# A macaron block of two gated FFNs around decayed linear attention: a reordering of the steps of all engines, with the second x tile loaded ahead of a weight

### Which function is being tuned?

```python
def ffn(x):                      # mu_r, mu_k: per-channel token shift
    xr = mu_r * x + (1 - mu_r) * x_prev
    xk = mu_k * x + (1 - mu_k) * x_prev
    r = sigmoid(xr @ W_r.T)
    k = xk @ W_k.T
    return r * (square(relu(k)) @ W_v.T)

def attention(x):                # phi(u) = elu(u) + 1
    q, k, v = phi(x @ W_Q.T), phi(x @ W_K.T), x @ W_V.T
    S = g * S + outer(k_t, v_t)  # for every token t and head; g = sigmoid(decay_log)
    z = g * z + k_t
    out_t = (S q_t) / (z . q_t + 1e-6)
    return (out * sigmoid(x @ W_g.T + b)) @ W_O.T

x = x + 0.5 * ffn(layernorm(x))
x = x + attention(layernorm(x))
x = x + 0.5 * ffn(layernorm(x))
```

### What was edited?

The five order strings are written anew: no step is added or dropped on TensorE, but some splits of low parts move between VectorE and GpSimd. The load of x tile 1 is issued before that of the weight `fr` instead of after it. On TensorE the attention steps of a chunk are spread: `v:3` comes before `across:1`, `v:4` stands between `scores:3` and `across:2`, `k:6` between `within:3` and `across:3`, and so on. The code of the steps is untouched.

```diff
--- before.py
+++ after.py
@@ -32,58 +32,57 @@
 
 PE_ORDER = """
 warm:12 turn:0 warm:8 ffn_k:0a ffn_k:0b warm:7 turn:1 ffn_r:0 ffn_v:0a ffn_v:0b turn:2 ffn_k:1 ffn_r:1 ffn_v:1
-b_turn:0 turn:3 ffn_k:2 q:0 q:1 g:0 g:1 k:0 k:1 ffn_r:2 ffn_k:3 ffn_v:2 scores:0 v:0 ffn_r:3 k:2 g:2 q:2 k:3 state:0
-within:0 scores:1 across:0 g:3 ffn_v:3 q:3 v:1 v:2 v:3 state:1 within:1 scores:2 across:1 q:4 k:4 k:5 state:2 within:2
-scores:3 across:2 v:4 q:5 project:0 q:6 state:3 within:3 scores:4 across:3 k:6 project:1 g:4 state:4 within:4 k:7 v:5
-v:6 across:4 state:5 scores:5 q:7 project:2 turn:4 project:3 within:5 g:5 across:5 scores:6 state:6 v:7 within:6
-scores:7 across:6 turn:5 g:6 g:7 project:4 state:7 within:7 y_turn:6 across:7 project:5 ffn_r:4 y_turn:7 ffn_k:4
-project:6 turn:6 project:7 ffn_k:5 ffn_r:5 ffn_v:4 turn:7 ffn_v:5 ffn_k:6 ffn_r:6 ffn_k:7a ffn_k:7b ffn_v:6 ffn_r:7
-ffn_v:7a ffn_v:7b
+b_turn:0 turn:3 ffn_k:2 q:0 g:0 g:1 q:1 ffn_r:2 k:0 k:1 ffn_r:3 ffn_v:2 ffn_k:3 scores:0 v:0 q:2 k:2 g:2 g:3 k:3
+state:0 within:0 scores:1 across:0 ffn_v:3 q:3 v:1 v:2 state:1 scores:2 within:1 v:3 across:1 q:4 k:4 k:5 state:2
+within:2 scores:3 v:4 across:2 q:5 project:0 q:6 state:3 within:3 k:6 across:3 scores:4 project:1 g:4 within:4 state:4
+scores:5 k:7 v:5 v:6 state:5 across:4 q:7 project:2 turn:4 project:3 within:5 g:5 across:5 scores:6 v:7 state:6
+within:6 scores:7 across:6 turn:5 g:6 g:7 project:4 state:7 within:7 y_turn:6 across:7 project:5 ffn_k:4 y_turn:7
+project:6 ffn_r:4 project:7 turn:6 ffn_k:5 ffn_r:5 ffn_v:4 turn:7 ffn_k:6 ffn_v:5 ffn_r:6 ffn_k:7a ffn_k:7b ffn_v:6
+ffn_r:7 ffn_v:7a ffn_v:7b
 """
 ACT_ORDER = """
-rests:0 w_high:fk decays:0 prev_k:0 w_high:fr turned:0 w_high:fv relu:0a prev_r:0 relu:0b norm:1 square:0b
-mix_r_high:0 turned:1 prev_k:1 prev_r:1 ffn_gate:0 w_high:q w_high:k mix_r_high:1 turned:2 relu:1 prev_k:2 square:1
-prev_r:2 b_norm:0 mix_k_high:2 ffn_gate:1 x_high:0 turned:3 w_high:g prev_k:3 prev_r:3 q_neg:0 relu:2 q_exp:0 square:2
-mix_r_high:2 q_neg:1 square_high:2 q_exp:1 gates:0 gates:1 k_neg:0 mix_k_high:3 k_exp:0 w_high:v k_neg:1 k_exp:1
-relu:3 mix_r_high:3 square:3 ffn_gate:2 x_high:1 w_high:o values:0 ffn_gate:3 k_neg:2 k_exp:2 gates:2 square_high:3
-q_neg:2 q_exp:2 k_neg:3 k_exp:3 b_norm:2 gates:3 q_neg:3 q_exp:3 values:1 x_high:2 values:2 b_norm:3 values:3 y_high:0
-q_neg:4 q_exp:4 k_neg:4 k_exp:4 x_high:3 k_neg:5 k_exp:5 q_neg:5 q_exp:5 values:4 y_high:1 q_neg:6 q_exp:6 k_neg:6
-k_exp:6 gates:4 y_high:2 k_neg:7 k_exp:7 values:5 values:6 norm:4 y_high:3 q_neg:7 q_exp:7 turned:4 prev_k:4 prev_r:4
-gates:5 norm:5 values:7 mix_r_high:4 y_high:4 turned:5 prev_k:5 prev_r:5 gates:6 gates:7 y_high:5 mix_r_high:5
-mix_k_high:4 mix_k_high:5 y_high:6 y_high:7a ffn_gate:4 y_high:7b relu:4 square:4 turned:6 square_high:4 prev_k:6
-prev_r:6 relu:5 mix_k_high:6 square:5 square_high:5 mix_r_high:6 ffn_gate:5 turned:7 prev_k:7 prev_r:7 mix_k_high:7a
-relu:6 mix_k_high:7b square:6 square_high:6 relu:7a mix_r_high:7a mix_r_high:7b ffn_gate:6 relu:7b square_high:7a
+w_high:fk rests:0 prev_k:0 w_high:fr decays:0 turned:0 prev_r:0 relu:0a norm:1 mix_r_high:0 relu:0b turned:1 square:0b
+prev_k:1 prev_r:1 ffn_gate:0 w_high:k mix_r_high:1 turned:2 w_high:q relu:1 prev_k:2 square:1 ffn_gate:1 prev_r:2
+b_norm:0 mix_k_high:2 w_high:g x_high:0 turned:3 prev_k:3 prev_r:3 q_neg:0 relu:2 q_exp:0 square:2 mix_r_high:2
+gates:0 gates:1 q_neg:1 mix_r_high:3 q_exp:1 w_high:fv square_high:2 ffn_gate:2 k_neg:0 mix_k_high:3 k_exp:0 w_high:v
+k_neg:1 k_exp:1 x_high:1 ffn_gate:3 w_high:o relu:3 square:3 values:0 q_neg:2 square_high:3 q_exp:2 k_neg:2 k_exp:2
+gates:2 b_norm:2 gates:3 k_neg:3 k_exp:3 q_neg:3 q_exp:3 values:1 x_high:2 values:2 values:3 b_norm:3 q_neg:4 q_exp:4
+k_neg:4 k_exp:4 k_neg:5 k_exp:5 y_high:0 x_high:3 q_neg:5 q_exp:5 values:4 q_neg:6 y_high:1 q_exp:6 k_neg:6 k_exp:6
+gates:4 y_high:2 k_neg:7 k_exp:7 values:5 values:6 y_high:3 norm:4 q_neg:7 q_exp:7 turned:4 prev_k:4 prev_r:4
+mix_k_high:4 gates:5 values:7 norm:5 mix_r_high:4 turned:5 y_high:4 prev_k:5 prev_r:5 gates:6 gates:7 y_high:5
+y_high:6 mix_r_high:5 mix_k_high:5 relu:4 y_high:7a y_high:7b square:4 ffn_gate:4 square_high:4 turned:6 prev_k:6
+prev_r:6 relu:5 mix_k_high:6 square:5 ffn_gate:5 square_high:5 turned:7 mix_r_high:6 prev_k:7 prev_r:7 mix_k_high:7a
+mix_k_high:7b relu:6 square:6 square_high:6 mix_r_high:7a relu:7a relu:7b ffn_gate:6 mix_r_high:7b square_high:7a
 square_high:7b ffn_gate:7
 """
 DVE_ORDER = """
-stats:0a stats:0b moments:0 norm:0a norm:0b mix_k:0a mix_k:0b stats:1 moments:1 square:0a stats:2 moments:2 mix_r:0a
-mix_r:0b gammas:0 w_low:fv mix_r_low:0 norm:2 mix_k:1 mix_r:1 ffn_out:0a ffn_out:0b stats:3 residual:0b moments:3
-b_stats:0a b_stats:0b b_moments:0 mix_r_low:1 norm:3 mix_k:2 mix_r:2 ffn_out:1 residual:1 first_low:0 b_stats:1
-mix_k:3 mix_r:3 mask:0 b_moments:1 q_phi:0 w_low:k b_norm:1 q_phi:1 b_flip:1 mask:1 mix_r_low:2 k_phi:0 square_low:2
-k_flip:0 k_phi:1 k_flip:1 ffn_out:2 x_low:1 residual:2 b_stats:2 b_moments:2 w_low:o powers:0 k_phi:2 masked:0
-k_decay:0 q_phi:2 s_add:0 k_phi:3 s_add:1 b_flip:2 outputs:0 k_flip:2 ffn_out:3 y_flip:0 k_flip:3 b_stats:3
-b_moments:3 q_phi:3 q_decay:2 masked:1 s_add:2 b_flip:3 s_add:3 gated:0 outputs:1 y_flip:1 masked:2 q_phi:4 k_phi:4
-s_add:4 k_flip:4 s_add:5 k_phi:5 outputs:2 k_flip:5 masked:3 x_low:3 q_phi:5 gated:1 y_flip:2 s_add:6 b_residual:0
-q_decay:5 q_phi:6 s_add:7 outputs:3 masked:4 k_phi:6 b_residual:1 y_flip:3 gated:2 s_add:8 stats:4 s_add:9 k_decay:5
-moments:4 k_phi:7 k_flip:6 k_flip:7 gated:3 s_add:10 outputs:4 s_add:11 y_flip:4 q_phi:7 masked:5 b_residual:2
-b_residual:3 mix_k:4 stats:5 mix_r:4 moments:5 outputs:5 s_add:12 masked:6 y_flip:5 gated:4 s_add:13 outputs:6
-masked:7 mix_k:5 mix_r:5 gated:5 s_add:14 b_residual:4 y_low:5 gated:6 outputs:7 b_residual:5 stats:6 moments:6
-gated:7a gated:7b mix_r_low:5 norm:6 y_low:7a y_low:7b b_residual:6 mix_k_low:5 stats:7a b_residual:7 stats:7b mix_k:6
-moments:7 mix_r:6 norm:7a norm:7b square_low:5 mix_k_low:6 ffn_out:4 mix_r_low:6 mix_k:7a mix_k:7b mix_r:7a mix_r:7b
-ffn_out:5 mix_k_low:7b residual:5 square_low:6 square:7a mix_r_low:7b square:7b ffn_out:6 square_low:7b residual:6
-ffn_out:7a residual:7a ffn_out:7b residual:7b
+stats:0a stats:0b moments:0 norm:0a norm:0b w_low:fk stats:1 mix_k:0a mix_k:0b moments:1 stats:2 mix_r:0a mix_r:0b
+moments:2 square:0a w_low:fr mix_r_low:0 norm:2 mix_k:1 mix_r:1 ffn_out:0a ffn_out:0b stats:3 moments:3 mix_r_low:1
+residual:0b b_stats:0a b_stats:0b b_moments:0 gammas:0 norm:3 mix_k:2 mix_r:2 ffn_out:1 mix_k_low:2 residual:1
+first_low:0 b_stats:1 mix_k:3 mix_r:3 b_moments:1 mask:0 q_phi:0 b_norm:1 mix_r_low:2 w_low:k b_flip:1 mask:1 w_low:fv
+q_phi:1 mix_r_low:3 square_low:2 k_phi:0 k_flip:0 k_phi:1 k_flip:1 ffn_out:2 residual:2 b_stats:2 b_moments:2 powers:0
+w_low:o q_decay:0 square_low:3 q_phi:2 masked:0 k_phi:2 k_flip:2 s_add:0 b_flip:2 k_phi:3 s_add:1 outputs:0 ffn_out:3
+k_flip:3 y_flip:0 q_phi:3 masked:1 b_stats:3 s_add:2 q_decay:3 b_moments:3 s_add:3 x_low:2 outputs:1 masked:2 b_flip:3
+q_phi:4 gated:0 k_phi:4 s_add:4 y_flip:1 s_add:5 k_phi:5 k_flip:4 k_flip:5 masked:3 outputs:2 q_phi:5 gated:1
+b_residual:0 y_flip:2 s_add:6 s_add:7 q_phi:6 k_phi:6 masked:4 outputs:3 b_residual:1 y_flip:3 gated:2 k_decay:5
+s_add:8 stats:4 s_add:9 k_flip:6 k_phi:7 moments:4 k_flip:7 s_add:10 gated:3 outputs:4 s_add:11 y_flip:4 b_residual:2
+masked:5 q_phi:7 b_residual:3 mix_k:4 stats:5 mix_r:4 moments:5 outputs:5 masked:6 gated:4 s_add:12 y_flip:5 masked:7
+s_add:13 outputs:6 mix_k:5 mix_r:5 gated:5 s_add:14 b_residual:4 y_low:5 gated:6 outputs:7 b_residual:5 stats:6
+moments:6 gated:7a gated:7b y_low:7a b_residual:6 y_low:7b norm:6 mix_k_low:5 mix_r_low:5 b_residual:7 stats:7a
+stats:7b square_low:4 moments:7 mix_k:6 mix_r:6 norm:7a norm:7b mix_k_low:6 ffn_out:4 square_low:5 mix_k:7a mix_k:7b
+mix_r:7a mix_k_low:7a mix_r:7b ffn_out:5 residual:5 square_low:6 square:7a mix_r_low:7a square:7b mix_r_low:7b
+square_low:7a ffn_out:6 residual:6 ffn_out:7a residual:7a ffn_out:7b residual:7b
 """
 POOL_ORDER = """
-rstd:0 w_low:fr rstd:1 w_low:fk rstd:2 residual:0a rstd:3 b_rstd:0 w_low:q mix_k_low:2 w_low:g b_rstd:1 mix_k_low:3
-w_low:v mix_r_low:3 b_rstd:2 q_decay:0 q_decay:1 s_decay:1 square_low:3 s_decay:2 residual:3 k_decay:1 b_rstd:3
-x_low:2 s_decay:3 k_decay:2 s_decay:4 q_decay:3 s_decay:5 k_decay:3 q_decay:4 y_low:0 s_decay:6 s_decay:7 y_low:1
-k_decay:4 q_decay:6 s_decay:8 s_decay:9 rstd:4 s_decay:10 y_low:2 s_decay:11 y_low:3 q_decay:7 k_decay:6 s_decay:12
-rstd:5 s_decay:13 s_decay:14 mix_r_low:4 y_low:4 k_decay:7 mix_k_low:4 y_low:6 rstd:6 square_low:4 rstd:7 residual:4
-mix_k_low:7a mix_r_low:7a square_low:7a
+rstd:0 rstd:1 rstd:2 residual:0a rstd:3 b_rstd:0 w_low:q w_low:g b_rstd:1 mix_k_low:3 w_low:v x_low:1 b_rstd:2
+q_decay:1 k_decay:0 q_decay:2 s_decay:1 s_decay:2 k_decay:1 residual:3 s_decay:3 b_rstd:3 k_decay:2 s_decay:4
```

(7 more changed lines are left out.)

### Where does the old version spend its time?

The page is one execution under the profiler, slowest core; times in us unless marked ns, Lnnn a source line. Parts: engine busy times, 40 slices in busy tenths (PEclk is TensorE's granted clock), DMA queues, the critical chain, the costliest instruction groups (busy, mean ns, idle before and its releaser), DMA issues.

```text
span 136.7 us, 4738 instructions; the slowest of 8 cores (134.8 to 136.7 us)
## 1 busy us (share of the span) xinstructions
PE 128.0 (94%) x1794; PEld 119.7 (88%) x1794; DVE 109.8 (80%) x252; ACT 96.7 (71%) x197; POOL 72.3 (53%) x105
## 2 busy tenths in 40 slices
PE   6698998999999999999899599999999999999990
PEld 6696876999989999889899499889989999999990
DVE  0559996899879679959798747799897899889883
ACT  3279999999896972896708223696659765899940
POOL 5249078660864862967291850466757463335320
PEclk9999999999999999999999959999999999999999
DMA  4999910000314002262405210306301100000304
GB/s 106 213 309 312 330 43 5 0 0 5 77 27 126 7 5 61 73 167 50 112 8 133 77 30 2 82 0 142 93 5 43 43 5 0 0 0 7 131 23 153
DMA packets 10678, 10.27 MB, mean 75 GB/s; under 512 B 1312, under 2 KB 9248, under 8 KB 10656
## 3 DMA queue, kind: packets, MB, share of 16 engines
q1 hardware_dynamic: 10368, 9.84, 26.1%
q10 hardware_dynamic: 288, 0.14, 0.4%
HBM read 4.47 MB, written 1.05 MB: 40 GB/s over the span
## 4 chain that ended last, share of the span: by engine, by line
PE 83%; ACT 6%; issue 3%; DVE 3%; DMA 2%; POOL 1%; ACTq 0%; DVEq 0%; POOLq 0%
PE ring L996 64%; PE ps_num L1170 4%; PE ring L1192 3%; PE ps_num L1142 3%; PE ring L1032 3%; PE ps_qk L1132 3%; DMA X<-x 2%; PE ring L1061 1%; PE ring L1076 1%; ACT xn_b L573 1%; ACT mix_r L624 1%; ACT ksq L644 1%; PE ring L1201 1%; DVE fout L850 1%; ACT mix_k L626 1%
## 5 line engine op out<-in xcount | busy, mean ns | idle before, releaser
L542 POOL TENSOR_TENSOR Sd<-S,power 128x260 f32<-128x260 f32 x14 | 8.7, 625 | 16.1 <-DVE S L917 16.1
L784 DVE BATCH_NORM_STATS2 bn<-X 128x6 f32<-128x256 f32 x24 | 9.0, 413 | 2.8 <-DMA X<-x 2.7
L531 POOL TENSOR_TENSOR rs<-ve,m_half 128x2 f32<-128x2 f32 x12 | 9.4, 787 | 3.3 <-DVE ve L794 2.3
L704 ACT ACTIVATE gate<-ring,half_b 128x256 f32<-128x256 f32 x16 | 6.5, 473 | 5.0 <-PE ring L996 5.0
L687 ACT ACTIVATE ex_k<-ring 128x512 f32<-128x512 f32 x8 | 4.8, 596 | 7.2 <-PE ring L996 7.2
L687 ACT ACTIVATE ex_q<-ring 128x512 f32<-128x512 f32 x8 | 4.8, 596 | 6.1 <-PE ring L996 6.0
L1020 PE MATMUL ps_num<-blank 128*128 128x128 f32 x54 | 8.0, 312 | 1.1 <-DVE blank L740 1.1
L878 DVE SCALAR_TENSOR_TENSOR phi_k<-ring,ex_k 128x512 f32<-128x512 f32 x8 | 5.5, 684 | 4.3 <-ACT ex_k L691 4.1
L892 DVE STREAM_TRANSPOSE raw_<-phi_k 128x512 f32<-128x512 f32 x8 | 8.8, 1110 | 0.0
L1020 PEld LDWEIGHTS ps_num<-blank 128*128 128x128 f32 x54 | 7.7, 227 | 1.1 <-DVE blank L740 1.1
L725 ACT ACTIVATE yh<-yg 128x512 fp32r<-128x512 f32 (+1 forms) x9 | 5.2, 582 | 4.9 <-DVE yg L963 3.9
(11 more groups left out here) (154 smaller groups left out, 454.9 us busy)
## 6 DMA issues: line engine op xcount, KB each, us to landing
kt<-raw_ SPq DMA_DIRECT2D x16, 128.0 KB, 2.6
yt<-raw_ SPq DMA_DIRECT2D x24, 64.0 KB, 2.1
out<-X SPq DMA_DIRECT2D x8, 128.0 KB, 1.8
X<-x SPq DMA_DIRECT2D x3, 256.0 KB, 7.0
xn_f<-xn_f SPq DMA_DIRECT2D x12, 64.0 KB, 2.1
phi_k<-w_k SPq DMA_DIRECT2D x1, 512.0 KB, 7.9
phi_q<-w_q SPq DMA_DIRECT2D x1, 512.0 KB, 9.0
qd<-w_v SPq DMA_DIRECT2D x1, 512.0 KB, 9.8
```

Source lines behind the costliest of these rows:

```text
L531: pool.tensor_tensor(rs[:, at_, :], ve[:, at_, :], m_half[:, :], ALU.pow).then_inc(s_rstd[key], 1)
L542: pool.tensor_tensor(Sd[:, :, :], S[n % STATES][:, :, :], power[:, :, HALF:HALF + 1].to_broadcast((P, PT, V1)), ALU.mult).then_inc(s_Sd, 1)
L784: last = dve.bn_stats(bn[:, at_, z, :], X[:, Z * g + z, :])
```

### How fast was the old version?

| | |
|---|---|
| time, median of 3 runs | 138.83 us (138.69 to 139.17) |
| the profiled execution's own time | 138.54 us |
| its span, slowest core (core 7) | 136.7 us; the others 134.8 to 136.5 us |
| busy share | PE 94%, PEld 88%, DVE 80%, ACT 71%, POOL 53% |
| chain that ended last | PE 83%, ACT 6%, issue 3%, DVE 3%, DMA 2%, POOL 1% |
| PE idle before an instruction with nothing to wait for ("issue") | 2.0 us in 2 gaps, the longer 1.6 us |
| PE's other waits | 1.1, 1.0, 0.5, 0.3, 0.2, 0.2 and 0.2 us, all before 24 us |
| ACT busy, 10 to 20 and 20 to 30 us | 9.81 and 10.00 us |
| DVE busy, 60 to 70 and 70 to 80 us | 8.58 and 8.59 us |
| ACT copy of w_fv into its high part | 0.62 us, starts at 9.48 us |
| x tile loads, 256 KB each | median 7.0 us from issue to landing; w_fk 4.3, w_fr 5.5, w_fv 6.3 us |

### What was expected?

TensorE was taken to bound the kernel after the opening, and ScalarE's chain up to the second norm to bound the opening. The sum: 138.8 - 1.6 - 0.4 - 0.5 = 136.3 us, range 134.9 to 138.2.

### What happened to the run time?

The edit saved 1.4% of the run time.

The changed kernel takes 136.94 us (136.7 to 137.64, 4 runs); the kernel before, timed beside it, takes 139.0 us (138.69 to 139.34, 4 runs). The ratio is 0.9859, with a 95% interval from 0.9815 to 0.9904: faster by 1.4%, clear of the noise.

What follows compares the result with a forecast made beforehand.

Steps and rivals of the forecast that it cites:

- the gap inside `across:3`: TensorE's 1.65 us stop in the fourth attention run, taken for late instructions; most of 2.0 us should go, 1.6 counted.
- the other gap: TensorE's second gap after 23.4 us, 0.35 us long, counted with the 1.65 us one in the 2.0 us.
- built up over four runs: In attention on TensorE: the shortage of instructions was said to build up over four runs of tiny matmuls.
- such waits: TensorE's waits for masked scores or state sums, which may take back part of the gain; left to the range.
- The opening: ScalarE's chain up to the second norm: tile 1's norm about 0.7 us earlier, filling ScalarE's small gaps; 0.4 us counted.
- The clock: Core 7's half clock just after the gap, about 1.6 us in all; part may go with the gap, 0.5 us counted.

### Why was the prediction right, and where only by its sum?

**Main cause.** The kernel before lost 1.65 us on every core in the middle of the fourth run of small attention matmuls, since its next 16 KB of instructions came late: on core 7 their read began at 75.44 us, and TensorE ran out at 76.1 us and resumed at 78.03 us. On some cores the clock then fell to half. Moving the one projection `k:6` into that run, with all else as it was, took the kernel from 139.12 to 136.26 us. The read began no sooner (75.28 us), but TensorE needed it only at 77.8 us. Taking `k:6` out of that run in the changed kernel brought a stop of 0.8 to 1.4 us back, with 1.5 us of waits for VectorE beside it, and 140.4 us. The full change gave 136.94 against 139.0.

**The gap.** The prediction took the gap inside `across:3`, the last step of the fourth run, where TensorE waited for no engine, for late instructions, and counted 1.6 us for its removal. The cause holds. With 26 more instructions put among the warm-up matmuls of the opening the gap opened 13 matmuls sooner, with 64 more it left the fourth run for the third, and always at instruction 1977 or 1720 of TensorE's stream. In the changed kernel 0.1 to 0.4 us of it are left. But the prediction also took the other gap, of 0.35 us before `across:2`, for the same thing, built up over four runs. That step was wrong: this was a wait for data, as the timeline of the kernel before shows (core 7):

```profile
67.11 0.43 DVE L917 TENSOR_TENSOR S<-Sd,ring 128x260 f32<-128x260 f32 x1 [0.55 <-PE ring L1192]
...
67.61 0.59 PEld L1170 LDWEIGHTS ps_num<-S,qd 64*64 64x64 f32 x32 [0.46 <-issue]
```

VectorE's state sum ends at 67.11 + 0.43 = 67.54 us, and TensorE, which needs it, loads its weights at 67.61. With 26 and with 64 more instructions ahead this wait of 0.35 us stayed ahead of `across:2`, where the other moved. Nothing builds up over the runs; what counts is where a block of instructions ends.

**What came back.** On a core without a dip the 1.65 us hardly show: median span 135.1 us before and 134.6 after, 0.5 less. Core 0's stretch from the second norm's first transpose to the last matmul went from 108.13 to 107.57 us, where the two gaps had been 2.0 us. So 1.4 came back there. The change of TensorE between small runs and other steps costs: a three-pass step takes 1.42 us between others, 1.51 beside a run, 1.60 between two, and there are 30 such changes in place of 24, worth some 0.5 us, an estimate that no run tested by itself. Another 0.7 us are waits: on core 0, 0.1 us ahead of `scores:4`, 0.2 ahead of `turn:5`, 0.1 ahead of `state:7` and 0.2 ahead of `across:7`. Some 0.2 us stay unaccounted for. The one ahead of `across:7` is for a state sum again, though the profile calls it issue (timeline of the kernel after, core 7; 106.97 + 0.42 = 107.39):

```profile
106.97 0.42 DVE L916 TENSOR_TENSOR S<-Sd,ring 128x260 f32<-128x260 f32 x1
...
107.45 0.59 PEld L1169 LDWEIGHTS ps_num<-S,qd 64*64 64x64 f32 x32 [0.50 <-issue]
```

The prediction named such waits but took nothing off for them. With `k:6` alone moved, there are only 26 changes, core 0's stretch is 106.60 us, 1.53 less than before and nearly the whole gap, and the median span is 134.2 us.

**The opening.** The prediction counted 0.4 us for statistics of tile 1 in VectorE's idle time and an earlier norm on ScalarE. It got 0.0: from the first transpose to that of the second norm it took 17.00 us before and 16.96 after, and up to 17.46 on other cores. The norm of tile 1 did start 0.7 us sooner relative to the first transpose, but ScalarE was 97% to 100% busy from 10 to 30 us, before and after, with nearly the same work, so a step done early only changed places with another. That term failed. Loading tile 1 early was worth about 1 us only to the new order, which with the old load took 138.0 us; in the kernel before nothing waited for that tile.

**The clock.** The prediction gave 0.5 us for a part of the dip. It was the largest part: on core 7 the clock stood at half for 3.41 us, from 2.7 us after the gap had begun.

Windows view of the kernel before, core 7, the gap, the dip, and after it:

```profile
76.30:78.00 1.70, 0.08 (x4) 0.00 (x0) 1.48 (x3) 0.00 (x0) 1.70 (x3) 1.00 0.18 46
79.06:82.47 3.41, 3.41 (x18) 3.41 (x17) 1.42 (x4) 1.23 (x2) 1.56 (x2) 0.50 0.09 22
82.50:90.00 7.50, 7.50 (x102) 6.46 (x104) 6.10 (x13) 3.86 (x9) 2.53 (x7) 1.00 0.14 38
```

The third number from the right is the granted clock: 1.00, then 0.50 (1.2 of 2.4 GHz), then 1.00. Without the gap this did not occur: in 8 executions each with and without, counting the changed kernel's 4 and the 4 with `k:6` alone moved, 15 of 64 cores had a low clock before and 0 of 64 without; the changed kernel with the old load order adds 0 of 32. With `k:6` put back behind the run, and a gap of 0.8 to 1.4 us, it was 6 of 40. How often a core falls differed between two chips: on the other one it was 42 of 88 for the kernel before, and 37 of 64 for the kernel with 26 more instructions and a gap of 1.8 to 2.3 us, so that no run shows by how much a longer gap adds to it. A fallen core spans about 2 us more (137.1 against 135.1), and with 8 cores one at least fell every time. So the slowest core's median fell from 137.3 to 135.15 us: 0.5 from the schedule, some 1.6 from the clock.

**The sum.** Forecast were 136.3 us, within 134.9 to 138.2, and 136.94 came. The terms were 1.6 for the gap, 0.4 for the opening and 0.5 for the clock; measured were 0.5 net of what came back, 0.0, and about 1.6. The sum was near because an overrated schedule and an underrated clock set each other off.

The Trainium skill, in "Runtime: NRT & Kernel Launch", section "Instruction fetch mechanics", says that an engine's instructions are refilled in blocks of 16 KiB, 256 instructions, and that the cost of crossing a block's end is "mostly hidden". The 14 reads for 3,711 records and the shift from 1977 to 1720 agree with the size; the gap of 1.65 us shows a crossing that was not hidden. The section gives TensorE room for 2048 instructions; the stop at the 1977th with six blocks read before it (1977 - 1536 = 441 there at the start) points to about two blocks in use, and the measurement decides. In "TensorE: Matmul & The Clock Gate", Part 1, it says that the throttled state is the default and activity releases it; the low clocks, which come after the gap and again after the last matmul (from 133.4 us on core 3 of the changed kernel), agree.

What stays open is why that read started as late as 75.44 us. The block before it ends at instruction 1720, which TensorE reached at 72.0 us, 3.4 us earlier. Its progress alone does not set the read: with 26 more instructions ahead TensorE reached that point at 70.6 us, and the read began at 75.58 us, no sooner. In both kernels four small-packet moves of `k`, issued from 71.6 to 73.5 us, were on their way. With 64 more instructions TensorE came there at 70.0 us, the moves were issued only from 73.7 us on, and the read began ahead of them, at 72.53 us. This points to those moves but does not show it: with 26 more instructions the DMA engines stood all but idle from 69.5 to 72.5 us and the read did not start, and the other reads of the kernel before began between 1.7 us ahead of the end of a block and 4.1 us after it. No run moved the DMAs alone.

### What carries over to other kernels?

When a busy engine stops in the middle of a step that contains no wait, count its instructions up to the stop: if the same ordinal comes back when you reorder or pad the stream, its instructions arrive late, and a step of few, long instructions moved into the dense run can cure it, as here. Look at how the slowest core differs from the others before pricing such a gap: on eight cores, a short stop that makes one core in four lose its clock, or on another chip one in two, costs more through that core than through the stop. And try the smallest part of a large reordering by itself, since here one step gave all that was measured (136.26 us) and the rest added nothing that the runs can tell (136.94 us).

### What did the runs show of the hardware?

- TensorE's stop came at the 1977th instruction in six different programs or orders (before; changed, with a remainder of 0.1 to 0.4 us; `k:6` alone, with up to 0.6 us; `k:6` put back; old load order; 26 more waits), within one record, and at the 1720th with 64 more.
- Some 1,977 instructions had gone by when the seventh read was needed: 1977 - 6 x 256 = 441 of the program's instructions were there at the start, less than two blocks.
- TensorE resumed 2.2 to 3.1 us after such a read began, while the fourth run of 128 small matmuls, 256 instructions with their weight loads, takes 2.2 us without a stop.
- A stop of 1.65 us was followed by a mean clock of 0.988 or less (a half clock of 3.41 us on core 7) on 15 of 64 cores of one chip and 42 of 88 of another; without the stop it was 0 of 64.
- 40 redundant waits became 26 instructions in the compiled stream, two waits in one where three stood in a row.
